# Routing MLP of a slot mixer: four token tiles in one 512-wide matmul, statistics moved into its loop, slot-state product moved behind it

**Profile.** How to read it: one execution, slowest core, us unless ns; L and a number is a source line. 1 busy time by engine, 2 the same in 40 slices (tenths; PEclk the granted TensorE clock), 3 DMA queues, 4 the chain that set the end, 5 groups by cost and what they waited for, 6 DMA issues and landing times.

```text
span 946.4 us, 8901 instructions; the slowest of 8 cores (919.4 to 946.4 us)
## 1 busy us (share of the span) xinstructions
PE 418.3 (44%) x2610; PEld 194.6 (21%) x2610; DVE 329.7 (35%) x1056; ACT 256.1 (27%) x330; POOL 144.6 (15%) x83
## 2 busy tenths in 40 slices
PE   0005435345443500287878888756222246532230
PEld 0000000000000000165656666422111111100000
DVE  0003542444345288501010010356301010188883
ACT  0003234332422410122232232477100110043342
POOL 2003113123321310000000000100000000045444
PEclk9996555555555555558785577666555557555555
DMA  7997999999800010001111111000353233224244
GB/s 194 258 287 140 111 111 112 111 111 110 113 0 0 1 33 0 1 1 35 35 36 33 35 34 35 2 1 1 80 120 73 61 89 89 66 90 178 104 162 177
DMA packets 69294, 76.40 MB, mean 81 GB/s; under 512 B 53216, under 2 KB 57312, under 8 KB 68640
## 3 DMA queue, kind: packets, MB, share of 16 engines
q0 software_dynamic: 4800, 22.25, 20.8%
q1 hardware_dynamic: 64448, 53.60, 19.2%
HBM read 68.72 MB, written 36.70 MB: 111 GB/s over the span
## 4 chain that ended last, share of the span: by engine, by line
PE 33%; DVE 31%; issue 10%; ACT 8%; DMA 8%; another core or an unknown queue 7%; DVEq 1%; ACTq 1%; POOLq 0%; POOL 0%; SPq 0%
DVE bn6x L193 13%; PE p_h L542 11%; DVE bn6c L193 4%; DMA whhT<-wih_bf 4%; DVE tmp L174 4%; PE pcs L387 3%; PE pcs L395 3%; PE p_h L546 3%; ACT anb L208 2%; PE p_xt L532 2%; PE p_si L659 2%; PE ptot L399 2%; ACT x3b L208 2%; DVE x3t L196 2%
## 5 line engine op out<-in xcount | busy, mean ns | idle before, releaser
L542 PE MATMUL p_h<-x3t,sb_w1a 128*128 128x128 bf16 x1024 | 107.9, 269 | 37.7 <-DVE x3t L196 24.6
L413 POOL TENSOR_TENSOR sb_x<-anb,sb_x 128x1024 f32<-128x1024 f32 x32 | 74.3, 2340 | 183.0 <-ACT anb L208 183.0
L387 PE MATMUL pcs<-x1b,s_tri 128*128 128x512 bf16 x64 | 32.7, 615 | 141.6 <-ACT anb L208 137.1
L542 PEld LDWEIGHTS p_h<-x3t,sb_w1a 128*128 128x128 bf16 x1024 | 80.2, 120 | 52.8 <-issue 43.8
L208 ACT ACTIVATE stat<-stat 128x2 f32<-128x2 f32 (+1 forms) x64 | 13.1, 204 | 276.2 <-DVE stat L185 274.8
L193 DVE BATCH_NORM_STATS2 bn6c<-pcs 128x6 f32<-128x512 f32 x64 | 39.9, 685 | 134.1 <-PE pcs L395 128.8
L196 DVE COPY x3t<-p_xt 128x1024 bf16<-128x1024 bf16 x32 | 22.1, 692 | 182.6 <-PE p_xt L532 182.6
L193 DVE BATCH_NORM_STATS2 bn6x<-sb_x 128x6 f32<-128x512 f32 x128 | 77.5, 679 | 0.0
L1152 POOL TENSOR_TENSOR sb_x<-fnb,sb_x 128x1024 f32<-128x1024 f32 x24 | 55.8, 2338 | 81.5 <-ACT fnb L208 81.5
L1090 PE MATMUL p_f<-sb_sv,sb_alphaT 64*128 64x512 bf16 x64 | 31.8, 607 | 70.8 <-ACT fnb L208 64.0
L208 ACT ACTIVATE htb<-p_h 128x512 bf16<-128x512 f32 x32 | 19.1, 597 | 152.8 <-PE p_h L546 149.2
(11 more groups left out here) (174 smaller groups left out, 565.4 us busy)
## 6 DMA issues: line engine op xcount, KB each, us to landing
sb_x<-x SPq DMA_DIRECT2D x8, 2048.0 KB, 38.0
out<-sb_x SPq DMA_DIRECT2D x8, 2048.0 KB, 6.8
whh_bf<-Whh POOLq DMA_DIRECT2D x1, 6144.0 KB, 61.0
wih_bf<-Wih POOLq DMA_DIRECT2D x1, 6144.0 KB, 117.4
wv_bf<-wv POOLq DMA_DIRECT2D x1, 2048.0 KB, 144.4
wvp_bf<-wvp POOLq DMA_DIRECT2D x1, 2048.0 KB, 162.9
wo_bf<-wo POOLq DMA_DIRECT2D x1, 2048.0 KB, 177.5
wst<-wv_bf SPq DMA_DIRECT2D x8, 256.0 KB, 2.6
```

Source lines behind the costliest of these rows:

```text
L387: ins = t.matmul(b[:, h * DH:(h + 1) * DH], c_tri[:], x1t[:, h * DH:(h + 1) * DH], start=True, stop=(j == 0))
L413: g.tensor_tensor(sb_x[:, j * D:(j + 1) * D], anb[:, (j % 3) * D:(j % 3 + 1) * D], sb_x[:, j * D:(j + 1) * D], op=OP.add).then_inc(sX2, 1)
L542: t.matmul(ph[:, jc * P:(jc + 1) * P], w1av[:, dc, jc * P:(jc + 1) * P], x3tv[:, dc * P:(dc + 1) * P], start=(jc == 0 and dc == 0), stop=F ...
```

**Timings so far.**

| | us |
|---|---|
| time, median of 3 (range) | 949.43 (949.12 to 954.88) |
| the profiled execution's own time | 947.96 |
| its span on the slowest core, core 5 | 946.4 |
| PE / DVE / ACT / POOL busy over the span | 418.3 / 329.7 / 256.1 / 144.6 |
| L387 (128x512 matmuls of stage 1), mean of one | 0.615 |
| L208 x3b (ACT scale, 128x1024), mean of one | 1.231 |
| L208 htb (Gelu, 128x512), mean of one | 0.597 |
| L196 x3t (DVE copy, 128x1024), mean of one | 0.692 |
| L373 (slot mean times w1, 8 matmuls), first and last start | 70.0 and 72.9 |

**Task.**

```python
x = x + layernorm(causal_mean(layernorm(x)))           # stage 1
u = layernorm(x)
h = gelu(concat[u, slot_mean] @ w1 + b1)               # 1024 (+1024 constant) -> 512, stage 2
logits = (h @ w2 + b2) / (abs(tau) + 0.1)              # 512 -> 64 slots
alpha = scatter(softmax(top8(logits)))                 # stage 3
si = alpha.T @ u / alpha.sum(0)
gi = si @ Wih.T + bih ;  gh = S @ Whh.T + bhh          # S is an input, 64 x 1024
...  # GRU cell on 64 slots, attention among slots, layernorm, two projections: stage 4
x = x + layernorm(alpha @ slot_values2)                # stage 5
```

**Change tried.** The tile loop of stage 2 becomes a loop over groups of four tiles. DVE's copy writes the four transposed tiles side by side into x3t4, and one matmul takes 512 columns of it, with four PSUM banks p_h4 as accumulators. The output is then hidden units by tokens in four banks, so the constant part (slot mean times w1, plus b1) is a per-partition bias of Gelu; it is formed by 32 one-column matmuls at the start, and DVE adds b1 before its first statistics of stage 1. DVE's statistics of stage 2 run inside the group loop, one group ahead of the scaling; ACT loads the Sqrt and the Gelu table once per group. The four banks leave no room for p_gh, so the eight slices of Whh are multiplied at the start of stage 3's PE block, and copied at the end of its DVE block.

```diff
+            v.wait_ge(sINI, 2)
+            val["scT"] = VTT(sb_cT[:], p_init[:, 8:12], sb_b1T[:], OP.add)
...
-            for dc in range(8):
-                t.matmul(p_init[0:1, :], sb_smT[:, dc:dc + 1], sb_w1b[:, dc * DH:(dc + 1) * DH],
-                         start=(dc == 0), stop=False)
+            for qc in range(4):
+                for dc in range(8):
+                    ins = t.matmul(p_init[:, 8 + qc:9 + qc],
+                                   w1bv[:, dc, qc * P:(qc + 1) * P],
+                                   sb_smT[:, dc:dc + 1], start=(dc == 0), stop=(dc == 7))
...
         def _(v):
+            def xt4(j):
+                v.wait_ge(sTT, j + 1)
+                v.wait_ge(sHH, j // 4)
+                val["xt4", j] = VCP(
+                    x3t4[:].rearrange("p (c t k) -> p c t k", t=4, k=P)[:, :, j % 4, :],
+                    p_xt[j % 2][:].rearrange("p (c k) -> p c k", k=P))
             for g in range(NG):
                 ...  # VBN x8, combine
-                v.wait_ge(sSSG, V(("sq3", g), 0))
-                val["pA3", g] = post(SM_S3, SM_B3, SM_G3, SM_M3, 4 * g, 4)
+                if g >= 1:
+                    v.wait_ge(sSSG, V(("sq3", g - 1), 0))
+                    val["pA3", g - 1] = post(SM_S3, SM_B3, SM_G3, SM_M3, 4 * (g - 1), 4)
+                    for j in range(4 * (g - 1), 4 * g):
+                        xt4(j)
...
         def _(sc):
+            for G in range(NG + 2):
+                if G < NG:
+                    sc.preload_act_table(AF.Sqrt)
+                    sc.wait_ge(sSVG, V(("cA3", G), 0))
+                    val["sq3", G] = SACT(..., AF.Sqrt)
+                    sc.preload_act_table(AF.Gelu)
+                    for t4 in range(4):
+                        j = 4 * G + t4
+                        sc.wait_ge(sSVG, V(("pA3", G), 0))
+                        if j >= 2:
+                            sc.wait_ge(sTT, j - 1)
+                        val["x3", j] = SACT(x3b[:, (j % 2) * D:(j % 2 + 1) * D], ...)
+                if 0 <= G - 1 < NG:
+                    H = G - 1
+                    sc.wait_ge(sHH, H + 1)
+                    for jc in range(4):
+                        ins_g = SACT(htb4[:, jc * DH:(jc + 1) * DH], p_h4[jc][:],
+                                     AF.Gelu, bias=sb_cT[:, jc:jc + 1])
...
         def _(t):
+            for G in range(NG + 2):
+                if 0 <= G - 1 < NG:
+                    H = G - 1
+                    t.wait_ge(sSVG, V(("xt4", 4 * H + 3), 0))
+                    if H >= 1:
+                        t.wait_ge(sSSG, V(("gel", H - 1), 0))
+                    for dc in range(8):
+                        for jc in range(4):
+                            ins = t.matmul(p_h4[jc][:, 0:DH],
+                                           w1av[:, dc, jc * P:(jc + 1) * P],
+                                           x3t4[:, dc * DH:(dc + 1) * DH],
+                                           start=(dc == 0), stop=(dc == 7))
+                    ins.then_inc(sHH, 1)
+                if 0 <= G - 2 < NG:
+                    ...  # logits of group G-2, 20 matmuls
+                if G < NG:
+                    for t4 in range(4):
+                        ...  # wait for x3(j) and xt4(j-2)
+                        for dc in range(8):
+                            ins = t.transpose(p_xt[j % 2][:, dc * P:(dc + 1) * P],
+                                              x3v[:, dc * P:(dc + 1) * P], c_eye[:])
+                        ins.then_inc(sTT, 1)
...  # stage 3, PE: in the old kernel this stood inside the tile loop
+            for dc in range(8):
+                t.wait_ge(semWT[dc], 16)
+                for gc in range(24):
+                    ins = t.matmul(p_gh3[:, gc * NS:(gc + 1) * NS],
+                                   whhT[:, gc * P:(gc + 1) * P],
+                                   sb_St[:, dc * NS:(dc + 1) * NS], ...)
+                ins.then_inc(sGHc, 1)
             for j in range(NT):
                 t.wait_ge(sSVG, V(("alf", j), 0))
...  # stage 3, DVE, at its end
+            v.wait_ge(sGHc, 8)
+            val["ghe"] = VCP(sb_gh[:], p_gh3[:])
```

More of the change, by code:

```diff
@@ L132, in _build @@
         sb_smT = sbt("sb_smT", [P, 8], BF16)
-        sb_b1row = sbt("sb_b1row", [1, DH], BF16)
-        sb_c = sbt("sb_c", [1, DH], BF16)
         sb_cT = sbt("sb_cT", [P, 4])
+        sb_b1T = sbt("sb_b1T", [P, 4])
         sb_St = sbt("sb_St", [P, 8 * NS], BF16)
@@ L257, in _ @@
         def _(g):
-            g.dma_start(out=sb_b1row[:], in_=w_d["b1"].rearrange("(o j) -> o j", o=1)).then_inc(semGi, 16)
+            g.dma_start(out=sb_b1T[:], in_=w_d["b1"].rearrange("(c p) -> p c", p=P),
+                        allow_slow_non_contiguous=True).then_inc(semGi, 16)
             g.dma_start(out=sb_tau[:], in_=w_d["tau"].rearrange("(o j) -> o j", o=1).broadcast_to((P, 1))).then_inc(semGi, 16)
@@ L328, in _ @@
             sc.wait_ge(sINI, 2)
-            val["sini"] = SACT(sb_c[:], p_init[0:1, :], AF.Identity)
+            pass
             for j in range(NT + 3):
@@ L371, in _ @@
             t.wait_ge(sSVG, V("vini", 0))
-            for dc in range(8):
-                t.matmul(p_init[0:1, :], sb_smT[:, dc:dc + 1], sb_w1b[:, dc * DH:(dc + 1) * DH],
-                         start=(dc == 0), stop=False)
-            t.matmul(p_init[0:1, :], c_tri[0:1, 0:1], sb_b1row[:],
-                     start=False, stop=True).then_inc(sINI, 1)
+            w1bv = sb_w1b[:].rearrange("p (c j) -> p c j", j=DH)
+            for qc in range(4):
[3 more added lines that the diff above has]
+                                   sb_smT[:, dc:dc + 1], start=(dc == 0), stop=(dc == 7))
+            ins.then_inc(sINI, 1)
             for j in range(NT):
@@ L435, in _build @@
         x3b = sb2b("x3b", [P, 2 * D], BF16)
-        x3t = sb2b("x3t", [P, D], BF16)
-        htb = sb2b("htb", [P, 2 * DH], BF16)
+        x3t4 = sb2b("x3t4", [P, 4 * D], BF16)
+        htb4 = sb2b("htb4", [P, 4 * DH], BF16)
         sb_L = sb2b("sb_L", [P, NT * NS])
@@ L446, in _build @@
         es2p = ExitStack()
-        p_xt = es2p.enter_context(nc.psum_tensor("p_xt", [P, D], BF16))
-        p_h = [es2p.enter_context(nc.psum_tensor("p_h0", [P, DH], F32)),
-               es2p.enter_context(nc.psum_tensor("p_h1", [P, DH], F32))]
+        p_xt = [es2p.enter_context(nc.psum_tensor("p_xt0", [P, D], BF16)),
+                es2p.enter_context(nc.psum_tensor("p_xt1", [P, D], BF16))]
+        p_h4 = [es2p.enter_context(nc.psum_tensor(f"p_h4{i}", [P, DH], F32))
+                for i in range(4)]
         p_lg = [es2p.enter_context(nc.psum_tensor("p_lg0", [P, DH], F32)),
                 es2p.enter_context(nc.psum_tensor("p_lg1", [P, DH], F32))]
-        p_gh = es2p.enter_context(nc.psum_tensor("p_gh", [P, 24 * NS], F32))
         @blk.sync
@@ L468, in _ @@
         def _(v):
+            def xt4(j):
+                if j == 0:
+                    v.wait_ge(sX2, NT)
+                v.wait_ge(sTT, j + 1)
[3 more added lines that the diff above has]
+                    p_xt[j % 2][:].rearrange("p (c k) -> p c k", k=P))
             for g in range(NG):
@@ L474, in _ @@
                 val["cA3", g] = combine(SM_M3, SM_V3, bn6x, 4 * g, 4, None)
-                v.wait_ge(sSSG, V(("sq3", g), 0))
-                val["pA3", g] = post(SM_S3, SM_B3, SM_G3, SM_M3, 4 * g, 4)
-            val["nmu3"] = VCP(b3bf[:], stat[:, SM_B3 * NT:SM_B3 * NT + NT])
[L478 to L483, removed]
@@ L484, in _ @@
-            val["ghe"] = VCP(sb_gh[:], p_gh[:])
+                if g >= 1:
[3 more added lines that the diff above has]
+                        xt4(j)
+            v.wait_ge(sSSG, V(("sq3", NG - 1), 0))
+            val["pA3", NG - 1] = post(SM_S3, SM_B3, SM_G3, SM_M3, 4 * (NG - 1), 4)
+            val["nmu3"] = VCP(b3bf[:], stat[:, SM_B3 * NT:SM_B3 * NT + NT])
@@ L486, in _ @@
+            for j in range(4 * (NG - 1), NT):
+                xt4(j)
         @blk.scalar
         def _(sc):
[L488 to L508, removed]
@@ new lines, in _ @@
+            for G in range(NG + 2):
+                if G < NG:
+                    sc.preload_act_table(AF.Sqrt)
+                    sc.wait_ge(sSVG, V(("cA3", G), 0))
+                    val["sq3", G] = SACT(SC(SM_G3, 4 * G, 4), SC(SM_V3, 4 * G, 4), AF.Sqrt)
+                    sc.preload_act_table(AF.Gelu)
[4 more added lines that the diff above has]
+                            sc.wait_ge(sTT, j - 1)
+                        val["x3", j] = SACT(x3b[:, (j % 2) * D:(j % 2 + 1) * D],
+                                            sb_x[:, j * D:(j + 1) * D], AF.Identity,
+                                            bias=SC(SM_B3, j), scale=SC(SM_S3, j))
+                if 0 <= G - 1 < NG:
+                    H = G - 1
+                    sc.wait_ge(sHH, H + 1)
+                    if H >= 1:
+                        sc.wait_ge(sWW, 4 * (H - 1) + 4)
+                    for jc in range(4):
```

(68 more changed lines are left out.)

**Estimate beforehand.** Serial statistics, then a tile loop bound by PE and hand-offs between transposes, copy and matmuls. About 94 us gained less 55 lost gives 39 net, a little lost to stage 3's clock: likeliest 908 us, range 884 to 934.

**After the run.** The kernel now needs 7.5% less time.

The changed kernel takes 878.55 us (median of 10, 873.06 to 881.12), against 958.15 us for the kernel before beside it (median of 10, 946.40 to 966.62). The ratio, with executions left out on both sides in which a die ran longer at a lower clock, is 0.9248, 95% interval 0.9214 to 0.9282: 7.5% faster, 71 us on 949. The profiled execution took 878.15 us, and the span of its slowest core, core 2, was 876.6 us.

The account below looks back on a forecast made before the run.

Parts of the forecast that it names:

- The matmuls start near 360 us: Start of stage 2's loop: statistics hide behind the matmuls except two groups and the first scalings; start near 360 us, not 397.
- 6 to 8 us in the open per group: Stage 2's group loop: logits, two pairs of transposes with a scaling between, and four Gelus stay exposed, 6 to 8 us.
- A block takes 15.4 us at the low clock and 9.8 at the high one: Stage 2's group loop: 32 matmuls of 512 columns per group, each priced as four old ones, 15.4 or 9.8 us.
- 19 us a period in the mean, loop and tail to 512 us: Stage 2's group loop: 19 us mean period; eight periods and tail end near 512 us against 606, about 94 us gained.
- Seven loads and the last slice make 50 us, on the path: Between stages 2 and 3: Whh slices stand alone, seven at 6.7 us plus the last with its bias, 50 us lost.
- 3.5 us at the start for the one-column matmuls: Kernel start: DVE waits for the 32 one-column matmuls, about 3.5 us lost.
- A lower clock in stage 3: Stage 3: starts behind a PE that mostly waits, so a little of the gain goes to a lower clock.
- The way to the other side: Stage 2's loop: low clock throughout, period about 27 us, exposed Whh slices eat the rest, 955 us; chance slower 0.03.

**Why the prediction was right about the direction, and short in size.**

The forecast was 908 us, range 884 to 934. The measured median, 878.6 us, lies a little below that range; the way was right and the gain was larger.

The main cause of the measured 7.5%: the matmul loop of stage 2 shrank from 208.8 to 125.6 us, because its tiles go through in groups of four with the constant part in Gelu's bias. With both the wide matmuls and the hidden statistics undone, these two alone took the loop from 221.1 to 128.8 us (both with the Whh slices behind it). PE no longer stops for DVE's copy at every tile, and gets the high clock more of the time. What such stops cost is shown by the old tile loop with its 128-column and one-row matmuls, where only PE's order, the ACT order that follows it and two buffers were changed: 120.4 us instead of 221.1, clock 0.95 to 0.98 instead of 0.57 to 0.72, time ratio to the kernel before 0.958 instead of 1.066. How the 83 us of the changed loop divide is an estimate: 10.8 us are the slice matmuls that moved out, 30 to 37 us the 128 one-row matmuls that fell away, and the other 35 to 42 us the fewer stops (PE's idle time fell by 12 us) and the higher clock (0.84 against 0.69). The one-row matmuls were never taken away alone.

The second part is the hidden statistics: putting them back ahead of the loop costs 42 us. Against both stands the exposed loading of the Whh slices: without seven of the eight loads the kernel took 833.2 us instead of 878.6.

Point by point:

- "The matmuls start near 360 us": right, 357.0. The statistics are hidden but for two groups, as forecast, at a price of 3 us at most inside the loop.
- "6 to 8 us in the open per group": right. From the start of the first block to the end of the last are 118.3 us, of which the blocks are 71.9; the seven gaps are 6.6 us each.
- "A block takes 15.4 us at the low clock and 9.8 at the high one; 19 us a period in the mean, loop and tail to 512 us": this is the term that was mis-sized. The period was 15.5 us and the loop ended at 482.6, 29 us earlier than forecast, which is nearly the whole difference between the forecast 39 us and the 70 us of the profiled spans. The blocks took 9.0 us in the mean, where 19 us a period had allowed 12.4. Both factors of the term were too high.
  - The price: a block takes 7.07 us at the high clock instead of 9.8, and at the low one its matmuls follow each other every 0.427 us (465.8 to 470.9 us), which makes 13.7 us instead of 15.4. The width is not the reason, since with four narrow matmuls for each wide one blocks took the same within 0.15 us at equal clock. The prices were read from old groups of eight, 0.61 and 0.96 us, which stood behind a stop or behind a one-row matmul; behind transposes the same eight take 0.45 and 0.85 us.
  - The clock: the forecast put it about halfway between the levels, and it was at 0.84 over the loop. Halfway at the measured prices a block would take 10.4 us. By this estimate some 2 us of the 3.4 are the price and 1.4 the clock.
- "Seven loads and the last slice make 50 us, on the path": right, 52.4, and shown to be real by the run without the loads. What the sum did not see is that in the old kernel this move alone costs 63 us: 51 for the slices on their own and 12 for a loop that lost 10.8 us of work. On the eight cores that loop's clock was 0.57 to 0.72 instead of 0.69 to 0.84, so the 24 matmuls in a row of each slice had been holding it up. With groups of four the loop has the clock without them (0.84), and the cost did not appear.
- "3.5 us at the start for the one-column matmuls": 1.4. The wait from the end of the weight load to the first statistics grew from 2.5 to 3.9 us; the 32 matmuls took 1.01 us.
- "A lower clock in stage 3": right for the clock, 0.53 against 0.58, but it cost nothing that shows. The stage took 59.0 us against 61.0, with the copy of gh, 1.7 us, at its end. The remaining part of the kernel was 3.1 us longer in the profiled execution; 0.9 us of it lies in the loads of the Wih slices, and the rest was not traced.
- The way to the other side, a period of 27 us at a low clock throughout, did not come near. Table loads and statistics did not set the period: without them in the loop it was 15.3 us instead of 15.5.
- Two small slips of the sum: its own terms give 21.4 to 23.4 us and 15.8 to 17.8 us for a period at the two clocks, not 22 to 24 and 15.5 to 17, and 949 less 39 is 910 us, before the loss in stage 3 that was to be added, not 908. Neither moves the result's place.

The Trainium skill, TensorE: Matmul & The Clock Gate, section "What's actually happening", says that the default state is throttled and that activity releases the throttle. The traces agree: 0.50 through the waits between slices, and 1.00 through 109 us of unbroken work on the slowest core of the tile loop without stops. In the old tile loop a stop of 1.2 us in each tile of 7.4 us was enough for a clock of 0.57 to 0.72.

**What to carry to other kernels.**

When PE stands at the low granted clock inside its busiest loop, look first for the short stop that recurs: reordering so that the next tile's transposes stand ahead of this tile's matmuls, or doing several tiles between two stops, removes the stop and also buys the clock, and in the old tile loop the second was worth more than the first (some 60 us against 38). Before pricing a loop from old rows, check what stood around the instruction and which clock the row had: here groups of eight next to one-row matmuls took 0.55 us where the same eight behind transposes took 0.45, and a short block that looked like the high clock had one of 0.85. And before a dense side product is moved out of a loop, look at what the clock does around it, and at which loads stood hidden behind the loop.

**What the runs showed of the hardware.**

- The width of a matmul did not matter. At the high clock eight matmuls of 128 columns behind the transposes took 0.45 us (56 ns each), and 32 of 512 columns took 7.07 us (221 ns each, 55 ns for 128 columns); at the low clock it was 0.85 us for eight (106 ns each) and 427 ns for 512 columns. The Trainium skill, TensorE: Matmul & The Clock Gate, section "Back-to-back issue gap", gives about 131 ns as the sustained time for 512 columns and 216 ns for the isolated gap; this case's 221 ns agrees with the second and not with the first.
- A one-row matmul is not small: at the high clock it took 0.16 us, nearly as much as three full ones of 128 columns, and the eight matmuls behind it took 0.55 us instead of 0.45.
- Eight cores held the high clock together: 0.95 to 0.98 on each over 121 us of unbroken 128-column matmuls, with the rise at the start in it; on the slowest core it was 1.00 from 406 to 515 us.
- The transposing load of one slice took 5.1 to 6.0 us in the changed kernel and 5.4 to 6.9 us in the profiled execution with narrow matmuls, where the eight slices took 58.3 us (484.66 to 542.95) instead of 52.4. Why was not traced. This difference, 6 us, is larger than that of the loops, 3 us, so the total cannot tell what the width costs, and the loops were compared by their own lengths.
